# A graph attention layer on one core: a new order for the last passes, and odd half tiles issued by ScalarE

**Profiler page.** How to read it: one execution, slowest core, us unless ns; L and a number is a source line. 1 busy time by engine, 2 the same in 40 slices (tenths; PEclk the granted TensorE clock), 3 DMA queues, 4 the chain that set the end, 5 groups by cost and what they waited for, 6 DMA issues and landing times.

```text
span 881.8 us, 10145 instructions
## 1 busy us (share of the span) xinstructions
PE 618.1 (70%) x2626; PEld 458.5 (52%) x2626; DVE 504.7 (57%) x2337; ACT 534.4 (61%) x545; POOL 417.4 (47%) x453
## 2 busy tenths in 40 slices
PE   3747675776348678877668787686777877677776
PEld 2524343444136456665547665464656655455565
DVE  3447867776436366566537656653665665565452
ACT  2668878888765666566666556556565666664200
POOL 6323243440077656456464545646554555353340
PEclk9978989788558777778777787867787877676768
DMA  8999999999999999999999999999999999993220
GB/s 353 426 426 425 426 425 425 426 426 425 426 417 409 412 414 414 412 415 409 386 403 409 410 402 380 376 374 402 397 402 400 398 407 391 376 399 142 68 61 26
DMA packets 61164, 328.89 MB, mean 373 GB/s; under 512 B 10935, under 2 KB 11925, under 8 KB 27312
## 3 DMA queue, kind: packets, MB, share of 16 engines
q1 hardware_dynamic: 38016, 276.84, 76.9%
q0 software_dynamic: 17920, 42.46, 13.0%
q10 hardware_dynamic: 5168, 8.92, 2.7%
HBM read 319.62 MB, written 16.84 MB: 382 GB/s over the span
## 4 chain that ended last, share of the span: by engine, by line
DMA 60%; issue 16%; PE 10%; ACT 5%; DVE 4%; SPq 2%; POOL 2%; DVEq 1%; ACTq 0%; POOLq 0%
DMA adj_sb<-in_adj_dram 56%; DMA table<-arena 4%; PE pT L552 4%; ACT mask L409 4%; SPq L273 1%; PE packed L509 1%; PE pT L559 1%; PE pz L542 1%; POOL rstd L322 1%; DVE vals L673 1%; ACT arena L424 1%; POOL arena L331 1%; DVE arena L662 1%; PE pz L525 1%; SPq L267 0%
## 5 line engine op out<-in xcount | busy, mean ns | idle before, releaser
L409 ACT ACTIVATE mask<-adj_sb 128x4096 uint8<-128x4096 int32 x128 | 463.4, 3620 | 271.2 <-DMA adj_sb<-in_adj_dram 257.6
L384 POOL DMA_INDIRECT arena<-table,idx x320 | 334.3, 1045 | 281.9 <-DVE idx L722 118.2
L552 PE MATMUL pT<-arena,wts 128*128 128x256 f32 x512 | 183.8, 536 | 0.6 <-DVE wts L774 0.5
L509 PE MATMUL packed<-mask,shifts 128*128 128x512 f16 x512 | 147.5, 418 | 25.5 <-ACT mask L409 25.3
L552 PEld LDWEIGHTS pT<-arena,wts 128*128 128x128 f32 x512 | 142.5, 286 | 31.2 <-issue 0.5
L542 PE MATMUL pz<-wexp,band 128*128 128x12 f32 x256 | 56.6, 355 | 102.7 <-ACT wexp L431 102.7
L774 DVE TENSOR_TENSOR wts<-ident,wexp 128x1024 f32<-128x1024 f32 x32 | 39.2, 1226 | 145.6 <-ACT wexp L431 145.6
L542 PEld LDWEIGHTS pz<-wexp,band 128*128 128x128 f32 x256 | 53.5, 309 | 105.5 <-ACT wexp L431 105.5
L493 PE MATMUL pz<-arena 128*128 128x256 f32 x256 | 80.3, 469 | 33.2 <-DVE arena L648 23.0
L509 PEld LDWEIGHTS packed<-mask,shifts 128*128 128x128 bf16 x512 | 52.2, 107 | 92.1 <-ACT mask L409 35.8
L493 PEld LDWEIGHTS pz<-arena 128*128 128x128 f32 x256 | 57.7, 237 | 47.4 <-DVE arena L648 27.1
(11 more groups left out here) (99 smaller groups left out, 738.3 us busy)
## 6 DMA issues: line engine op xcount, KB each, us to landing
adj_sb<-in_adj_dram SPq DMA_DIRECT2D x256, 1024.0 KB, 16.2
table<-arena POOLq DMA_DIRECT2D x32, 258.0 KB, 6.4
xres<-in_x_dram SPq DMA_DIRECT2D x8, 1024.0 KB, 23.9
out_dram<-ot ACTq DMA_DIRECT2D x32, 256.0 KB, 8.2
arena<-table,idx POOLq DMA_INDIRECT x320, 6.3
arena<-in_L_gnn_W_dram ACTq DMA_DIRECT2D x1, 256.0 KB, 8.4
arena<-in_L_gnn_b_dram ACTq DMA_DIRECT2D x1, 128.0 KB, 11.5
arena<-in_L_gnn_a_dram ACTq DMA_DIRECT2D x1, 128.0 KB, 14.0
```

Of the source, the lines that this page charges most:

```text
L384: pool.indirect_dma_start(out=slots[:, u % 3, s, :], out_offset=None, in_=table[:, :], in_offset=bass.IndirectOffsetOnAxis(ap=idx[:, u % 2 ...
L409: nc.scalar.activation(mask[:, f % MRING, :].rearrange("p (c o) -> p o c", o=2), adj_sb[:, f % RING, :].rearrange("p (o c) -> p o c", o=2) ...
L509: last = nc.tensor.matmul(packed[k % RING][:, :], shifts[:, NJ * i + j, :], words[:, j * BW:(j + 1) * BW], start=False, stop=(i == 1 and j ...
L552: nc.tensor.matmul(acc[u % 2][:, t, :], diag[:, t, s, :], slots[:, u % 3, t * L + s, 0:D], start=(t == 0 and s == 0), stop=False)
```

**Starting point.**

| | before |
|---|---|
| time, median of 3 runs (lowest, highest) | 885.37 us (880.09, 886.42) |
| profiled execution, its time and its span | 883.57 us, 881.8 us |
| busy: TensorE, VectorE, ScalarE, GpSimd | 618.1, 504.7, 534.4, 417.4 us |
| DMA share and rate, 80 to 400 us | 1.01, 420 GB/s |
| DMA share and rate, 400 to 780 us | 1.00, 395 GB/s |
| DMA share and rate, 780 to 815 us; 815 to 850 us | 0.62, 247 GB/s; 0.24, 65 GB/s |
| share of the adjacency load in the chain of waits | 56% |
| SyncE waiting for ScalarE's scan before a load | 654.1 us in 122 waits |
| one packing matmul (four for each half) | 418 ns |
| granted TensorE clock, mean | 0.783 |

**Task.**

```python
h = jnp.maximum(_layernorm(x), 0.0)                 # x: 8192 x 256, f32
th = jnp.tanh(h @ W + b); inp = h @ W               # W: 256 x 256
e = (th @ a)[:, 0]
mask = (adj > 0) & (jnp.sum(th, axis=1) != 0)[None, :]
scores = jnp.where(mask, e[None, :], -1e30)
m = jnp.max(scores, axis=1, keepdims=True)
w = jnp.where(mask, jnp.exp(scores - m), 0.0)
out = x + (w / jnp.maximum(jnp.sum(w, axis=1, keepdims=True), 1e-30)) @ inp
```

**Patch.** The number of halves that are scanned by the end of each pass is set anew: nearly as before up to pass 25 of the second stage, then 118, 120, 122, 125 and 128 by the end of passes 26 to 30. From pass 28 on ("CLOSE"), packing and finding belong to the pass of their scan. The sums lag by two passes up to pass 28, which sums two units, and by one after it, so that the second stage has 33 passes in place of 34. On VectorE, finding stands at the end of each pass. And every odd half from the fifth on is loaded by ScalarE, right behind its scan of the half four places before.

```diff
     EARLY = 40
+    CLOSE = NU - 4
+    LAST_HALVES = {NU - 6: NH - 10, NU - 5: NH - 8, NU - 4: NH - 6, NU - 3: NH - 3}
     def halves(s):
+        n = s - S_UNIT
         if s < 2:
             return 0
-        if s <= S_UNIT:
+        if n <= 0:
             return EARLY * (s - 1) // (S_UNIT - 1)
-        return min(NH, EARLY + (NH - EARLY) * (s - S_UNIT) // (NU - 3))
+        if n < NU - 6:
+            return EARLY + (NH - 12 - EARLY) * n // (NU - 7)
+        return LAST_HALVES.get(n, NH)
+    def packed_by(s):
+        return halves(s) if s >= S_UNIT + CLOSE else halves(s - 1)
+    def found_by(s):
+        return (packed_by(s) if s >= S_UNIT + CLOSE else packed_by(s - 1)) // 2
     def packs(s):
-        return range(halves(s - 2), halves(s - 1))
+        return range(packed_by(s - 1), packed_by(s))
+    def ready_packs(s):
+        return [f for f in packs(s) if f < halves(s - 1)][:2]
     def finds(s):
-        return range(halves(s - 3) // 2, halves(s - 2) // 2)
+        return range(found_by(s - 1), found_by(s))
+    def sums(n):
+        if n < CLOSE:
+            return [c for c in (n - 2,) if c >= 0]
+        return [n - 2, n - 1] if n == CLOSE else [n - 1]
...
-            for f in range(RING, NH):                 # SyncE
+            for f in range(RING, NH, 2):
                 load_half(f)
...
+            def load_half(f):                         # ScalarE
+                act.wait_ge(scanned, f - RING + 1)
+                for q in range(2):
+                    act.dma_start(adj_sb[:, f % RING, q * QUARTER:(q + 1) * QUARTER],
+                                  adj_t[f // 2 // BATCH, f // 2 % BATCH, 2 * (f % 2) + q, :, :]).then_inc(adj_in[f % RING], 16)
             def scan(f):
...
+                if f % 2 == 1 and f + RING < NH:
+                    load_half(f + RING)
...
+            for n in range(NU + 1):                   # ScalarE, second stage
+                todo = list(scans(S_UNIT + n))
+                for c in sums(n):
                     weigh(c)
+                    for f in todo[:1]:
+                        scan(f)
+                    del todo[:1]
+                    if c:
+                        store(c - 1)
+                for f in todo:
                     scan(f)
...
+            for n in range(NU + 1):                   # TensorE, second stage
+                s = S_UNIT + n
+                ready = ready_packs(s)
                 if n == NU:
                     ...
+                if n > CLOSE:
+                    if n < NU:
+                        prefix(n)
+                    for c in sums(n):
+                        scores_back(c)
+                else:
+                    for c in sums(n)[:1]:
+                        scores_back(c)
+                    prefix(n)
+                for f in ready:
+                    pack(f)
+                if n < NU:
+                    look_up(n)
+                for c in sums(n):
+                    if c != sums(n)[0]:
+                        scores_back(c)
+                    weights_out(c)
+                    sum_rows(c)
+                    sum_places(c)
+                for f in packs(s)[len(ready):]:
+                    pack(f)
...
+            for n in range(NU + 1):                   # VectorE, second stage
+                if CLOSE < n < NU:
+                    row_slots(n)
+                if n == NU:
+                    losses()
+                    flags()
+                for c in sums(n)[:1]:
                     place_scores(c)
+                if n <= CLOSE:
                     row_slots(n)
+                for c in sums(n)[:1]:
+                    if c:
+                        finish(c - 1)
                     row_max(c)
                 if n < NU:
                     places(n)
+                for c in sums(n)[:1]:
                     diagonals(c)
                 if n < NU:
                     place_slots(n)
+                for c in sums(n)[:1]:
                     place_weights(c)
+                for c in sums(n)[1:]:
+                    place_scores(c)
+                    finish(c - 1)
+                    row_max(c)
+                    diagonals(c)
+                    place_weights(c)
+                for k in finds(S_UNIT + n):
+                    find(k)
+            finish(NU - 1)
```

More of the change, by code:

```diff
@@ L448, in _ @@
                     scan(f)
-            for s in range(S_UNIT, S_UNIT + NU + 2):
-                c = s - S_UNIT - 2
-                if 0 <= c < NU:
+            for n in range(NU + 1):
+                todo = list(scans(S_UNIT + n))
+                for c in sums(n):
                     weigh(c)
[L453 to L457, removed]
+                    for f in todo[:1]:
[4 more added lines that the diff above has]
+                for f in todo:
                     scan(f)
@@ L838, in _ @@
                     find(k)
-            for s in range(S_UNIT, S_UNIT + NU + 3):
-                n, c = s - S_UNIT, s - S_UNIT - 2
-                if 0 <= c < NU:
+            for n in range(NU + 1):
[5 more added lines that the diff above has]
+                for c in sums(n)[:1]:
                     place_scores(c)
-                if n < NU - 4:
+                if n <= CLOSE:
                     row_slots(n)
-                if 0 <= c - 1 < NU:
-                    finish(c - 1)
-                if 0 <= c < NU:
+                for c in sums(n)[:1]:
+                    if c:
+                        finish(c - 1)
                     row_max(c)
[L849 to L852, removed]
                 if n < NU:
                     places(n)
-                if 0 <= c < NU:
+                for c in sums(n)[:1]:
                     diagonals(c)
```

**Effect.** Change in run time: +1.3%.

The changed kernel takes 894.46 us (median of 4 runs, 892.78 to 896.39) against 884.6 us: a ratio of 1.0134 with a 95% interval of 1.0092 to 1.0177, so it is slower by about 1.3%. Ratios in this document are those on record; the quotient of two medians differs from them by up to 0.3%, which lies inside the intervals (here it is 1.0111). The profiled execution spans 894.6 us (before: 881.8 us).

What follows compares the result with a forecast made beforehand. The adjacency stream was taken to hold the kernel up to the last seven passes. The queue split counted nothing and the closing stretch 118 us against 115.4 us, so 885.4 plus 2.4 gave 888 us, range 874 to 901.

Steps and rivals of the forecast that it cites:

- The split over two queues: Loads of the adjacency stream: same bytes on the same triggers, so it was given nothing; ScalarE's issuing hides.
- The cost of the issue: On ScalarE: at most about 1 us of issuing for each half tile.
- The closing stretch: End of unit 25's sum to end of unit 31's: 118 us against 115.4 us in the kernel before.
- unit 31: Last sum: with the shorter lag its gathers no longer hide, so it ends some 17 us after unit 30.
- The starting point: End of unit 25's sum, 761.0 us before; by then as many halves are scanned and packed in either schedule.
- the double pass: Units 26 and 27 in one pass: 20.4 us less a 1.7 us pack, plus 12.3 us for a second unit, 31 us.
- Units 28 to 30: Closing passes: 19 us for unit 28 without a collect, 25 us each for 29 and 30 with a third pack.
- The rival that was called strongest: Adjacency stream: paired halves starve it 0.4 us in each of some 30 passes, 900 us; slower by over 1% had 0.31.

**Why the prediction was right and wrong.**

The main cause of the measured 1.3%: letting ScalarE issue the odd loads costs about 20 us, and the new closing order gives about 8 us back. With the closing order alone the kernel took 874.6 us (0.9903 of the time before); with ScalarE's loads alone it took 899.6 us (1.0172); with both, 894.5 us (1.0134). The two don't simply add up: in the old order the loads cost 15 to 18 us. The granted TensorE clock doesn't explain the loss; its mean over the runs is 0.781 in the changed kernel and 0.782 in the kernel before. The time lay inside the predicted range of 874 to 901 us, but that was luck in part: the forecast of 888 us, nearly no change, held two errors of opposite sign that partly cancelled. Slower by over 1% had been given a chance of 0.31, within 1% one of 0.47.

**The split over two queues was put at nothing, since the bytes stay the same and ScalarE, 61% busy, mostly waits for this data.** This is the step that failed. The 61% is a mean over two stages that differ. In the kernel before, ScalarE is busy for 167.8 of the 205 us from 45 to 250 us, 82%, and for 274.5 of the 450 us from 250 to 700 us, 61%. In the first stage a pass with one scan takes ScalarE just the time that the stream needs for one half. In ScalarE's timeline of the kernel before, from one scan to the next:

```profile
57.51 3.62 ACT L409 ACTIVATE mask<-adj_sb 128x4096 uint8<-128x4096 int32 x1
...
61.12 0.40 ACT L424 ACTIVATE arena<-arena 128x256 f32<-128x256 f32 x1
...
61.92 0.57 ACT L417 COPY arena<-pz 128x512 f32<-128x512 f32 x1
62.39 3.62 ACT L409 ACTIVATE mask<-adj_sb 128x4096 uint8<-128x4096 int32 x1
```

That is 4.88 us with no gap, and the 2.097 MB of a half (128 x 4096 x 4 bytes) at 426 GB/s take 4.92 us. The same pass of the changed kernel, with the two loads behind an odd scan:

```profile
66.74 3.62 ACT L437 ACTIVATE mask<-adj_sb 128x4096 uint8<-128x4096 int32 x1
...
70.48 0.82 ACTq L430 DMA_DIRECT2D adj_sb<-in_adj_dram  x2
71.40 0.42 ACT L454 ACTIVATE arena<-arena 128x256 f32<-128x256 f32 x1 [0.95 <-DVE arena L695]
...
72.22 0.56 ACT L447 COPY arena<-pz 128x512 f32<-128x512 f32 x1
72.68 3.62 ACT L437 ACTIVATE mask<-adj_sb 128x4096 uint8<-128x4096 int32 x1
```

It takes 5.94 us. The engine stands idle for 0.95 us while its queue waits for the scan and issues 0.82 us of loads; the bracket names VectorE, whose result came last by the profile, but the queue was issuing until 71.30 us, and the tanh stands behind it. Odd and even passes together come to 5.4 us for each half, which is more than the stream's 4.92 us: ScalarE sets the pace, and the stream waits for it. The timeline bears this out. From half 5 to half 28 no scan of the changed kernel stands idle for its data, where five did before (halves 11 to 15). Over these passes, some of which have no scan, a half takes 6.0 us where it took 5.6 us, and half 28 is scanned 19.5 us late: 9.2 us of that are there at half 4, and 10.2 us come after it. The cost of the issue was predicted rightly, at most about 1 us for each half tile. That it hides was read from a mean of the whole kernel, and it doesn't hide in the first stage.

**A load that overtakes.** The prediction did not see that halves 5 and 7, issued from a second queue, would get ahead of the loads of x and of half 4, which SyncE had issued before them. (Half 7 did so only in part.) The issues of the changed kernel between 26 and 66 us, with the median time to landing last:

```profile
adj_sb<-in_adj_dram SPq DMA_DIRECT2D x5, 1024.0 KB, 30.8
adj_sb<-in_adj_dram ACTq DMA_DIRECT2D x4, 1024.0 KB, 12.3
```

SyncE's took 30.8 us and ScalarE's 12.3 us. Half 4 was scanned at 61.9 us, where it was scanned at 52.6 us before, and ScalarE stood idle for 12.2 us ahead of it, with half 5 landed at 41.0 us but not to be scanned before half 4. With only these two halves given back to SyncE the changed kernel took 884.1 us. With only these two given to ScalarE, in the new closing order, it took 878.2 us, 0.4% over the closing order alone and inside the noise. And with ScalarE issuing from half 9 on it took no longer than with ScalarE issuing from half 45 on, 884.4 us. So each of the two effects of the first stage, alone, was mostly made up later, and only both together stayed: the changed kernel is 1.3% slower than the run without the overtaking. By the stream, 45 to 250 us ran at 425 GB/s with the closing order alone, at 408 with ScalarE issuing from half 9 on, and at 394 in the changed kernel.

The Trainium skill, in "DMA: Bandwidth & Descriptors", section "Queues, rings and completion order", says that each DMA engine takes turns between the queues that have work for it, packet by packet. The trace agrees: while half 5 landed, from 32 to 40 us, the two queues had half of the DMA engines' time each (packets, MB, share):

```profile
q1 hardware_dynamic: 240, 1.70, 50.9%
q10 hardware_dynamic: 230, 1.70, 50.4%
```

The Trainium skill, in "DMA: Bandwidth & Descriptors", section "Issuing engines are not separate DMA queues", says that issuing from several engines only saves the issuing sequencer's time. That agrees as well: on two queues no slice of the first stage moved more than 427 GB/s, where one queue had 426.

**The closing stretch, from the end of unit 25's sum to that of unit 31, was forecast at 118 us against 115.4 us.** The sign was wrong: with the closing order alone it was 109.8 us. The terms were 31 us for units 26 and 27, then 19, 25, 25 and 17 us for units 28 to 31; as rounded there they add up to 117 and not 118. Measured: 31.2, 17.5, 23.3, 24.0 and 13.9 us. The starting point (760.4 against 761.0 us) and the double pass were right. Units 28 to 30 were over-sized by 1 to 2 us each and unit 31 by 3 us: of the 17.9 us from its indices to its gathered scores, 16.2 us lie beside the pass of unit 30, where the prediction had about 14. In the changed kernel the stretch took 113.2 us; why ScalarE's loads lengthen it by 3.4 us isn't shown.

**The rival that was called strongest: halves land in pairs and starve the stream by 0.4 us in each of some 30 passes, which gives 900 us.** Its time came near the measured 894.5 us, but not in that way. Half of the 20 us goes with the first stage, where ScalarE's pace and the overtaking held the stream back: with ScalarE issuing from half 45 on alone, the kernel took 884.4 us. The other half stays in the second stage, and there the cost doesn't need halves that land out of order: with each half split over both queues, so that none could land ahead of another, the kernel took 886.4 us. What that second half is, the shared queues or ScalarE's time, stays open. Small loads in place of the large ones gave 884.1 us, but they took 6 to 7 us of DMA time themselves. These halves come from leaving loads out; in the traces the changed kernel is 14.0 us behind the closing order alone at half 40 and 19.4 us at its end.

**What to carry to other kernels.**

Before work is put on an engine, read its busy share in each stage, and the time of its loop against the stream's time for one tile; a mean of 61% hid a stage at 82% in which the engine already kept just the stream's pace. A second queue added no bandwidth to a stream that filled the DMA engines (426 GB/s on one, at most 427 on two), and it breaks the order in which the first queue would have landed: check what stands queued when the first load of the new queue is issued. Changes that come together are best timed apart, since one of these two gained about 1% and the other lost about 2%.

**What the runs showed of the hardware that had not been expected.**

A load issued by ScalarE held up its arithmetic: 0.8 us for two loads, and 0.95 us of idle engine with the wait for its own scan. A load of 1 MB on the second queue landed in 12.3 us while the first queue's loads, with others ahead of them, took 30.8 us (medians). And 84 loads of 8 bytes for each of 128 partitions, 0.09 MB in all, took 6 to 7 us of all 16 DMA engines.
